# Expert weights copied side by side in device memory, and loaded in one transfer per tile

## The diff under test

Two new tensors in device memory hold, for each expert and each of 128 partitions, all its weights in one row: 512 numbers (w1 and both halves of w2) in layer 1, 384 in layer 2. SyncE fills the first by three transfers within device memory in the scan of layer 0, the second by two in the attention of layer 1. The weights on chip become one buffer with the same layout, and the transfers per tile go from two to one. Arithmetic, tiles and buffer depths stay.

```diff
@@ def l0_scan(..., later) @@
             def _(sp):
                 sp.dma_start(fast.tern_int[:, :], ternary_dram).then_inc(tern_in, 16)
...
                 sp.wait_ge(later_in, 32)
+                later.issue(sp, joined)
+                later.wait(sp, joined)
@@ new @@
+class Joined:
+
+    def __init__(self, nc, stage, experts, parts):
+        self.nc, self.stage = nc, stage
+        self.parts = parts
+        self.weights = nc.dram_tensor(f"{stage}_joined", (experts, P, sum(width for width, _ in parts)), F32, kind="Internal").ap()
+
+    def issue(self, sp, joined):
+        at = 0
+        for width, view in self.parts:
+            sp.dma_start(self.weights[:, :, at:at + width], view).then_inc(joined, 16)
+            at += width
+
+    def wait(self, sp, joined):
+        sp.wait_ge(joined, 16 * len(self.parts))
+
+
+def join_l1(nc, w1_dram, w2_dram):
+    w2 = w2_dram.rearrange("e (k p) d -> k e p d", p=P)
+    return Joined(nc, "l1e", E1, [(F1, w1_dram)] + [(D, w2[k]) for k in range(F1 // P)])
@@ class Experts @@
-        self.w1, self.w2 = sb("w1", [D, self.HELD, F1]), sb("w2", [P, self.HELD, F1 // P, D])
+        self.w = sb("w", [P, self.HELD, F1 + F1 // P * D])
+        self.w1, self.w2 = self.w[:, :, 0:F1], self.w[:, :, F1:].rearrange("p j (k d) -> p j k d", d=D)
...
-        sp.dma_start(self.w1[:, at, :], w1_dram[e].rearrange("o d f -> d (o f)")).then_inc(arrived, 16)
-        sp.dma_start(self.w2[:, at, :, :], w2_dram[e].rearrange("o (k p) d -> p (o k) d", p=P)).then_inc(arrived, 16)
+        sp.dma_start(self.w[:, at, :], self.joined.weights[e].rearrange("o p w -> p (o w)")).then_inc(arrived, 16)
...
@@ class Gated @@
-        self.wgu, self.wd = sb("wgu", [D, self.HELD, 2 * F2]), sb("wd", [F2, self.HELD, D])
+        self.w = sb("w", [P, self.HELD, 2 * F2 + D])
+        self.wgu, self.wd = self.w[:, :, 0:2 * F2], self.w[:, :, 2 * F2:]
...
-        sp.dma_start(self.wgu[:, at, :], wgu_dram[e].rearrange("o d f -> d (o f)")).then_inc(arrived, 16)
-        sp.dma_start(self.wd[:, at, :], wd_dram[e].rearrange("o f d -> f (o d)")).then_inc(arrived, 16)
+        sp.dma_start(self.w[:, at, :], self.joined.weights[e].rearrange("o p w -> p (o w)")).then_inc(arrived, 16)
...
```

More of the change, by code:

```diff
@@ L689, in _, with l0_scan @@
                     quantise(c)
-def l0_scan(core, fast, w_gate_dram, w_out_dram, ternary_dram, bias_dram):
+def l0_scan(core, fast, w_gate_dram, w_out_dram, ternary_dram, bias_dram, later):
     nc = core.nc
@@ L770, in sets_of @@
             return slice(0 if c else 1, 2 if c < LAST else 1)
+        joined = sem("joined")
         with nc.Block() as block:
@@ L1607, in l1_loads, with l1_attention @@
         ("kr", [DL, D], kr), ("qr", [DL, HD], qr), ("gain", [P, 2 * D], qk_gain.partition_broadcast(P))])
-def l1_attention(core, lat, route, experts):
+def l1_attention(core, lat, route, experts, later):
     nc = core.nc
@@ L1659, in l1_attention @@
         earlier, totals = (out_ps[:, :, :].rearrange("p t d -> p (t d)")[:, i * NT * E1:(i + 1) * NT * E1] for i in range(2))
+        joined = core.sem("l1a_joined")
         with nc.Block() as block:
@@ L1892, in _, with __init__ @@
                 finish(B - 1)
+class Joined:
[13 more added lines that the diff above has]
+    return Joined(nc, "l1e", E1, [(F1, w1_dram)] + [(D, w2[k]) for k in range(F1 // P)])
 class Experts:
     HELD = 10
-    def __init__(self, core, local, tiles, w1_dram, w2_dram, gamma_dram, beta_dram):
+    def __init__(self, core, local, tiles, joined, gamma_dram, beta_dram):
         def sb(n, shape):
             return local.enter_context(core.nc.sbuf_tensor(f"l1e_{n}", shape, F32))
-        self.drams = w1_dram, w2_dram, gamma_dram, beta_dram
-        self.w1, self.w2 = sb("w1", [D, self.HELD, F1]), sb("w2", [P, self.HELD, F1 // P, D])
+        self.joined, self.drams = joined, (gamma_dram, beta_dram)
+        self.w = sb("w", [P, self.HELD, F1 + F1 // P * D])
+        self.w1, self.w2 = self.w[:, :, 0:F1], self.w[:, :, F1:].rearrange("p j (k d) -> p j k d", d=D)
         self.gamma, self.beta = sb("gamma", [P, D]), sb("beta", [P, D])
@@ L1909, in load_affine @@
     def load_affine(self, sp):
-        gamma_dram, beta_dram = self.drams[2:]
+        gamma_dram, beta_dram = self.drams
         sp.dma_start(self.gamma[:, :], gamma_dram.partition_broadcast(P)).then_inc(self.affine_in, 16)
@@ L1914, in load @@
     def load(self, sp, route, j):
-        w1_dram, w2_dram = self.drams[:2]
         at, arrived = j % self.HELD, self.w_in if j < self.HELD else self.later_in[j - self.HELD]
         e = bass.ds(sp.value_load(route.expert[0:1, j:j + 1], min_val=0, max_val=E1 - 1), 1)
-        sp.dma_start(self.w1[:, at, :], w1_dram[e].rearrange("o d f -> d (o f)")).then_inc(arrived, 16)
-        sp.dma_start(self.w2[:, at, :, :], w2_dram[e].rearrange("o (k p) d -> p (o k) d", p=P)).then_inc(arrived, 16)
+        sp.dma_start(self.w[:, at, :], self.joined.weights[e].rearrange("o p w -> p (o w)")).then_inc(arrived, 16)
     def wait(self, pe, j):
         if j == 0:
-            pe.wait_ge(self.w_in, 32 * self.HELD)
+            pe.wait_ge(self.w_in, 16 * self.HELD)
         elif j >= self.HELD:
-            pe.wait_ge(self.later_in[j - self.HELD], 32)
+            pe.wait_ge(self.later_in[j - self.HELD], 16)
 def l1_experts(core, lat, route, experts):
@@ L2128, with __init__ @@
     HELD = 20
-    def __init__(self, core, local, tiles, wgu_dram, wd_dram):
+    def __init__(self, core, local, tiles, joined):
         def sb(n, shape, dtype=F32):
             return local.enter_context(core.nc.sbuf_tensor(f"l2e_{n}", shape, dtype))
-        self.drams = wgu_dram, wd_dram
-        self.wgu, self.wd = sb("wgu", [D, self.HELD, 2 * F2]), sb("wd", [F2, self.HELD, D])
+        self.joined = joined
+        self.w = sb("w", [P, self.HELD, 2 * F2 + D])
+        self.wgu, self.wd = self.w[:, :, 0:2 * F2], self.w[:, :, 2 * F2:]
         self.index, self.half = sb("index", [P, 1], I32), sb("half", [P, 2])
@@ L2143, in load @@
     def load(self, sp, route, j):
-        wgu_dram, wd_dram = self.drams
         at, arrived = j % self.HELD, self.w_in if j < self.HELD else self.later_in[j - self.HELD]
         e = bass.ds(sp.value_load(route.expert[0:1, j:j + 1], min_val=0, max_val=E2 - 1), 1)
-        sp.dma_start(self.wgu[:, at, :], wgu_dram[e].rearrange("o d f -> d (o f)")).then_inc(arrived, 16)
-        sp.dma_start(self.wd[:, at, :], wd_dram[e].rearrange("o f d -> f (o d)")).then_inc(arrived, 16)
+        sp.dma_start(self.w[:, at, :], self.joined.weights[e].rearrange("o p w -> p (o w)")).then_inc(arrived, 16)
     def wait(self, pe, j):
         if j == 0:
-            pe.wait_ge(self.w_in, 32 * self.HELD)
+            pe.wait_ge(self.w_in, 16 * self.HELD)
         elif j >= self.HELD:
-            pe.wait_ge(self.later_in[j - self.HELD], 32)
+            pe.wait_ge(self.later_in[j - self.HELD], 16)
 def l2_loads(core, local, wq, wkvr, wo, bo, bg, bgu, bd):
@@ L3128, in build @@
         core = Core(nc, stack)
+        joined1 = join_l1(nc, io["l1_w1"], io["l1_w2"])
+        joined2 = Joined(nc, "l2e", E2, [(2 * F2, io["l2_wgu"]), (D, io["l2_wd"])])
         with ExitStack() as local:
@@ L3131, in build @@
             l0_project(core, fast, io["x"], io["l0_act_scale"])
-            l0_scan(core, fast, io["l0_w_gate"], io["l0_w_o"], io["l0_ternary"], io["l0_bias"])
+            l0_scan(core, fast, io["l0_w_gate"], io["l0_w_o"], io["l0_ternary"], io["l0_bias"], joined1)
             l0_finish(core, fast)
@@ L3138, in build @@
             route = Route(core, local, "l1", E1, 1, D + 1, scratch(nc, "l1", NT + E1 - 1, 1, D + 1), (2, 4, 8, 9))
-            experts = Experts(core, local, route.tiles, io["l1_w1"], io["l1_w2"], io["l1_gamma"], io["l1_beta"])
+            experts = Experts(core, local, route.tiles, joined1, io["l1_gamma"], io["l1_beta"])
             loads = l1_loads(core, local, io["l1_dq"], io["l1_uq"], io["l1_dkv"], io["l1_ukv"], io["l1_kr"], io["l1_qr"],
@@ L3143, in build @@
             l1_project(core, lat, loads, io["l1_wo"], io["l1_router"])
-            l1_attention(core, lat, route, experts)
+            l1_attention(core, lat, route, experts, joined2)
             l1_experts(core, lat, route, experts)
@@ L3153, in build @@
                 route = Route(core, local, "l2", E2, 2, D + 2, scratch(nc, "l2", tiles, 2, D + 2), (2, 4, 8, 16, 17))
-                gated = Gated(core, local, tiles, io["l2_wgu"], io["l2_wd"])
+                gated = Gated(core, local, tiles, joined2)
                 loads = l2_loads(core, local, io["l2_wq"], io["l2_wkvr"], io["l2_wo"], io["l2_bo"], io["l2_bg"], io["l2_bgu"], io["l2_bd"])
```

## What the kernel has to compute

```python
# layer 1: 8 experts, each token goes to one
top_idx = jnp.argmax(gate_probs, axis=-1)
xe = jnp.einsum('ne,nd->end', onehot, x_flat)
he = jax.nn.gelu(jnp.einsum('end,edh->enh', xe, expert_w1), approximate=False)   # expert_w1: 8 x 128 x 256
ye = jnp.einsum('enh,ehd->end', he, expert_w2)                                   # expert_w2: 8 x 256 x 128
out_flat = jnp.einsum('end,ne->nd', ye, onehot) * top_val[:, None]
...
# layer 2: 16 experts, each token goes to two
top_vals, top_idx = jax.lax.top_k(logits, TOPK)
gu = jnp.einsum('th,ehf->tef', xt, Wgu) + bgu[None]                              # Wgu: 16 x 128 x 256
gate = jnp.minimum(gu[..., ::2], LIMIT)
up = jnp.clip(gu[..., 1::2], -LIMIT, LIMIT)
gated = (up + 1.0) * gate * jax.nn.sigmoid(gate * ALPHA)
out_e = jnp.einsum('tef,efh->teh', gated, Wd) + bd[None]                         # Wd: 16 x 128 x 128
out = jnp.einsum('teh,te->th', out_e, cw)
```

## The kernel as it stood

| What | Value |
|---|---|
| Median of 3 runs | 872.61 us (870.76 to 876.57) |
| Time of the profiled execution | 865.89 us |
| Span of the profile | 864.1 us |
| Mean granted TensorE clock | 0.875 |
| Busy: TensorE, VectorE, GpSimd, ScalarE | 77%, 72%, 42%, 40% |
| First weight transfers of layer 1 issued | 366.69 us |
| Tiles of layer 1 multiplied | about 521 to 550 us |
| Tiles of layer 2 multiplied | about 655 to 713 us |
| Last tile of layer 2 taken by VectorE | 712.69 us |
| VectorE then idle until the results land | 2.20 us, up to 724.70 us |
| Engine busy in an indirect transfer of GpSimd | 0.96 to 0.97 us |
| A pair of weight transfers, issue to issue | 1.6 us |
| Code fetches (instruction queues) | 84 packets, 1.11 MB |

### Its profile

How to read it: one execution, slowest core, us unless ns; L and a number is a source line. 1 busy time by engine, 2 the same in 40 slices (tenths; PEclk the granted TensorE clock), 3 DMA queues, 4 the chain that set the end, 5 groups by cost and what they waited for, 6 DMA issues and landing times. The chain is left out here.

```text
span 864.1 us, 19757 instructions
## 1 busy us (share of the span) xinstructions
PE 663.1 (77%) x7268; PEld 524.2 (61%) x7268; DVE 618.9 (72%) x1705; ACT 347.8 (40%) x820; POOL 365.8 (42%) x515
## 2 busy tenths in 40 slices
PE   5497999999976657899999988307687960795996
PEld 3286777777755445777777868305676850453685
DVE  6995577777757583877777765286645957798986
ACT  4843122222220255566666643115224630575421
POOL 4430344444440545455555505752773774020111
PEclk9787799999999595899999999757697975798999
DMA  3000000000000400040000114417568543100001
GB/s 59 1 0 13 3 3 3 3 3 3 3 2 3 83 1 6 2 129 11 9 6 9 47 35 132 146 43 120 139 166 217 165 145 113 37 0 2 1 19 31
DMA packets 61700, 41.32 MB, mean 48 GB/s; under 512 B 11904, under 2 KB 58064, under 8 KB 61616
## 3 DMA queue, kind: packets, MB, share of 16 engines
q1 hardware_dynamic: 57840, 32.43, 15.1%
q0 software_dynamic: 3776, 7.78, 2.5%
HBM read 26.72 MB, written 13.47 MB: 47 GB/s over the span
## 5 line engine op out<-in xcount | busy, mean ns | idle before, releaser
L1816 ACT ACTIVATE l1a_weights<-l1a_score,l1a_low_top 128x128 f32<-128x128 f32 (+1 forms) x256 | 90.2, 424 | 34.6 <-DVE l1a_low_top L1848 30.1
L1848 DVE TENSOR_REDUCE l1a_low_top<-l1a_score 128x2 f32<-128x512 f32 (+1 forms) x96 | 66.1, 688 | 48.8 <-PE l1a_score L1725 48.0
L1676 POOL TENSOR_TENSOR l1a_q_of<-l1a_q_rows,l_quad_of 128x1024 fp32r<-128x1024 f32 x32 | 59.9, 1893 | 36.6 <-ACT l1a_q_rows L1805 36.6
L1871 DVE COPY l1a_weightsT<-l1a_flip 128x512 f32<-128x512 f32 x96 | 65.3, 680 | 0.9 <-PE l1a_flip L1760 0.8
L1722 PE MATMUL l1a_score<-l1a_k_rows,l1a_q_of 128*128 128x128 f32 (+1 forms) x256 | 53.6, 314 | 11.9 <-ACT l1a_weights L1816 9.6
L1760 PE MATMUL l1a_flip<-eye,l1a_weights 128*128 128x128 f32 x384 | 59.7, 279 | 0.1
L1356 POOL DMA_INDIRECT l_done<-l2e_done,l2r_rows x47 | 45.8, 975 | 27.2 <-DVE l2e_done L2589 16.5
L1722 PEld LDWEIGHTS l1a_score<-l1a_k_rows,l1a_q_of 128*128 128x128 f32 x256 | 38.6, 203 | 26.7 <-ACT l1a_weights L1816 19.0
L1760 PEld LDWEIGHTS l1a_flip<-eye,l1a_weights 128*128 128x128 f32 x384 | 47.7, 146 | 3.3 <-issue 1.0
L2999 POOL TENSOR_TENSOR l3t_h<-l3t_level,l3t_scale 128x704 f32<-128x704 f32 x8 | 11.1, 1385 | 72.3 <-DVE l3t_level L3110 63.6
L925 POOL TENSOR_TENSOR l0s_shared<-l0s_own,l0s_grown 128x512 f32<-128x512 f32 x16 | 17.2, 1073 | 55.1 <-DVE l0s_by_tokens_in L1034 43.5
(11 more groups left out here) (574 smaller groups left out, 1977.4 us busy)
## 6 DMA issues: line engine op xcount, KB each, us to landing
l2e_wgu<-in_l_wgu SPq DMA_DIRECT2D x47, 128.0 KB, 2.1
l1e_w<-in_l_w SPq DMA_DIRECT2D x46, 128.0 KB, 2.1
l_rows<-l2r_rows SPq DMA_DIRECT2D x1, 3055.0 KB
l2e_wd<-in_l_wd SPq DMA_DIRECT2D x47, 64.0 KB, 2.0
l2e_mixed<-l_done SPq DMA_DIRECT2D x8, 256.0 KB, 4.9
l_rows<-l1r_rows SPq DMA_DIRECT2D x1, 1483.5 KB, 11.0
l2r_rows<-l_rows SPq DMA_DIRECT2D x1, 1105.0 KB
l2r_rows<-l_rows SPq DMA_DIRECT2D x1, 1040.0 KB, 7.4
```

The lines of the kernel that those rows point to most:

```text
L1676: nc.gpsimd.tensor_tensor(q_of[i][:, 4 * g:4 * g + 4, :], rep(q_rows[:, g, :], 1, 4), rep(lat.quad_of[:, 0, 0:4], 2, L), ALU.mult).then_in ...
L1816: last = nc.scalar.activation(weights[s % 2][:, n * width:(n + 1) * width], score[s % 2][:, n * width:(n + 1) * width], ACT.Exp, bias=low_ ...
L1848: nc.vector.tensor_reduce(low_top[:, s % 2, 0:len(heads)], score[s % 2][:, :].rearrange("p (h k) -> p h k", k=key_tiles * P), AX.X, ALU.ma ...
L1871: nc.vector.tensor_copy(weightsT[s % 4][:, :], flip[s % 2][:, :]).then_inc(moved, 1)
```

## Measured

The kernel needs nearly the same time, 0.42% less.

| | Kernel before | Changed kernel |
|---|---|---|
| Median, 20 runs each | 870.68 us (864.27 to 876.57) | 865.75 us (864.00 to 873.38) |
| Ratio, 95% interval | | 0.9958 (0.9940 to 0.9976) |
| Profiled execution | 865.89 us, span 864.1 | 864.79 us, span 863.2 |
| Mean granted TensorE clock of it | 0.875 | 0.875 |

The change counts as no difference at 2%, and 0.42% faster by its interval. The ratio goes by all runs of both kernels, whose means are 866.87 and 870.51 us; the two medians alone would give 0.9943. The forecast was 873.0 us with a range of 866 to 880, so the median lies 0.25 us under the range. The two profiled executions differ by 0.9 us in span.

A forecast was written before the change was run, and what follows sets the result against it. The prediction took GpSimd's indirect returns, 1.27 us per tile in layer 1, to end both expert stages, not TensorE's weight waits. It summed 872.6 - 0.5 (path gain) + 0.9 (copies' disturbance) = 873.0 us, range 866 to 880.

The forecast's parts named there:

- The saved waits are off the path: Both expert stages: GpSimd's returns end them, so removing most of TensorE's 10.0 us weight idle gains 0 to 1 us.
- TensorE was to finish the two stages 2 and 6 us earlier: Expert stages of layers 1 and 2: TensorE finishing 2 or 6 us earlier only lengthens GpSimd's backlog.
- VectorE's rounding of the last layer's weights only moves forward: End of layer 2's expert stage: the rounding moves forward, but VectorE already waits 2.2 us for the results.
- The copies cost 0 to 2 us, 0.9 in the sum: Scan and start of attention: copies last about 16 and 24 us, disturbing engines by 0 to 2 us; 0.9 summed.
- The rival that had copies hold up code fetches and small loads for 10 us: Scan and attention: copies delay fetches and loads ten times for about 1 us, giving 883 us; slower over 1%: 0.09.
- The starting point, and nothing for the scatter: Whole kernel: the sum starts at 872.6 us for the kernel before; the range is 866 to 880.
- the sum's own rise: Whole kernel: 0.5 us gained on the path and 0.9 us added for disturbance by the copies, from 872.6 to 873.0.
- No change: Whole kernel: no change that can be told, 873.0 us, with chance 0.85 for within 1%.

## Review

### Why the prediction was right on the path and wrong on the time

**The saved waits are off the path: right, and shown.** The prediction said that GpSimd, which sends each finished tile back by an indirect transfer at 1.27 us per tile, ends both expert stages, and that TensorE's 10.0 us of idle time on weights would only lengthen its backlog. With one transfer per tile and no copies at all, the waits were gone and the kernel took 869.06 us against 869.00, ratio 0.9998 (0.9969 to 1.0027). In the changed kernel TensorE finishes layer 2's tiles 11.9 us earlier, GpSimd's pace in layer 1 stays at 1.27 us, and VectorE waits 14.46 us for the results instead of 2.20. Leaving 8 returns out of the changed kernel shortened its stretch of returns by 10.3 us, and it took 856.68 us against 869.08 of the kernel before. This is the main cause of the small effect: a queue of returns that is fed all the time hides what the change saves. With the 8 returns left out of both kernels, the same change was worth 5.4 us in the traces, and 856.68 against 862.86 us in the medians.

The Trainium skill, "DMA: Bandwidth & Descriptors", section "SWDGE vs HWDGE vs iDMA", says that transfers issued from GpSimd have their descriptors computed by software on its cores. The trace agrees as far as it goes: GpSimd is busy for 0.96 to 0.97 us in most indirect transfers of 128 rows, with the weights loaded in one transfer or in two.

**TensorE was to finish the two stages 2 and 6 us earlier: too small, and without effect.** From its first to its last tile as VectorE takes them, layer 1 took 26.9 us before and 21.7 after, layer 2 took 53.9 and 42.6. The prediction counted only the idle time on weights, 2.8 and 7.2 us. The rest is TensorE's clock: the same matmuls were busy 24.0 and 46.2 us at granted clocks of 0.96 and 0.91, and 21.6 and 42.0 us at 1.00 in the changed kernel. Some of the lower clock of layer 1 lies at its first tiles, ahead of its late weights.

**VectorE's rounding of the last layer's weights only moves forward: right but for a side effect.** It began after the last tile, at 701.0 us instead of 713.0, and so all of it ran beside returns. Five returns in a row took 1.55, 1.18, 1.06, 1.05 and 1.06 us instead of 0.96. Before, two took 1.55 and 1.19. The returns of layer 2 took 61.54 us instead of 61.15, and about 0.3 of these 0.4 us are the longer returns beside the rounding. The prediction had no such term.

**The copies cost 0 to 2 us, 0.9 in the sum: no cost was seen.** With the copies alone the kernel took 867.81 us against 869.00, ratio 0.9986 (0.9956 to 1.0016), an interval that ends at a cost of 1.4 us. The first copies lie in the scan, which with its finish took 201.7 to 201.9 us without them and 201.4 to 202.1 us with them, in three executions of either sort without further clock drops. The copies of the attention landed 11.0 and 13.6 us after their issue, so they were over in some 14 us where the prediction estimated 24. The rival that had copies hold up code fetches and small loads for 10 us did not come about.

**The starting point, and nothing for the scatter: this step failed.** The sum began at 872.6 us, the median of three executions, and the low end of the range, 866, lay only 6.6 us under it. The same kernel had medians of 870.68 us in 20 runs, 869.00 in 35 and 869.08 in 23, and single runs from 863.7 to 876.6. The changed kernel's median was 865.75 us in one set and 868.16 us in the other. Of the 7.3 us between 873.0 and 865.75, the starting point makes 1.9, the sum's own rise 0.4, and the measured difference between the kernels 4.9. From 870.68 us the same range would have been 864.1 to 878.1 and held the result. No term stood for executions that TensorE's clock makes longer or shorter: in the two comparisons 6 of the 43 runs of the kernel before and 13 of the 32 of the changed one took less than 866 us.

**No change: wrong by the first comparison, and its cause is open.** The first ratio was 0.9958 with an interval clear of 1. The second, with the same two kernels, was 0.9980 (0.9948 to 1.0012). Put together, the means are 867.48 us of 32 runs and 869.97 us of 43, a ratio of 0.9971 (0.9956 to 0.9987), so a small gain of 0.1 to 0.4% is likely, though most of it comes from the first comparison. The change taken apart gave 0.9986 for the copies with the old loads, 0.9998 for the new loads without copies, 0.9990 for layer 1 alone and 0.9975 for layer 2 alone, and each interval holds 1; none of these finds the gain. The fastest execution was 863.7 us of the kernel before and 863.9 us of the changed one. So at their fastest the two kernels are alike, and the medians differ by how often fast executions came. (One execution with layer 2 alone changed took 861.5 us, faster than all of these.) Whether the change made them more frequent, or chance did, was not separated.

What varies from run to run is large beside the gain. Two executions of the changed kernel differed by 8.3 us in span, and 8.1 us of that arose in scan and projections, where the same instructions ran at granted clocks of 0.91 and 0.69 instead of 0.94 and 0.73. In its first 20 runs, those at a mean clock of 0.877 took 864.0 to 864.8 us and that at 0.863 took 873.4. The first two profiled executions, one of each kernel, differ by 0.9 us, but single stretches by more. The attention of layer 1 was 1.65 us shorter in the changed kernel: in the kernel before the clock dropped there ahead of the first expert weights, which were issued at 366.69 us. With the change in layer 2 alone, copies included, the same drop was there, so the copies do not take it away. The stretch up to the first return of layer 1 and the stretch of its returns were 0.6 us shorter each, as the kernel before had another clock drop at its first tiles. The last stretch, from the loads of layer 2's results to the next layer, was 1.2 us shorter; between the two stretches of returns 2.5 us were given back. One small path from the change to a gain was seen: with the old loads, a weight wait of 1.94 us and a clock drop together made GpSimd idle 0.4 us more. That this happens often enough to make the gain was not shown.

The records of the granted clock know only 1.0 and 0.5 of full speed. The same group of four matmuls of the attention took 1.12 us in the kernel before, at the lower level, and 0.66 us in the changed one:

```profile
361.68 1.12 PE L1722 MATMUL l1a_score<-l1a_k_rows,l1a_q_of 128*128 128x128 f32 x4
```
```profile
360.18 0.66 PE L1730 MATMUL l1a_score<-l1a_k_rows,l1a_q_of 128*128 128x128 f32 x4
```

The Trainium skill, "TensorE: Matmul & The Clock Gate", section "Part 1: The HAM clock gate", states that TensorE's clock is either 1.2 or 2.4 GHz and nothing between; the traces agree.

### What to carry to other kernels

Before a wait is counted as a gain, look for the engine that drains the stage: if its rows say that it waits for nothing once its first steps are over, faster feeding buys nothing until that queue is shortened. Test it by leaving out a few of its steps in both kernels; that also prices what the change will be worth later, here 5.4 us. Where executions of one kernel spread over 12 us with TensorE's clock, a median of three is no base for a range, and a gain of 0.4% should be asked for in a second comparison before a cause is sought.

### What the runs showed of the hardware beyond what was expected

GpSimd's indirect transfers grow longer beside some of VectorE's work. The kernel after, GpSimd and then VectorE:

```profile
703.11 0.96 POOL L1360 DMA_INDIRECT l_done<-l2e_done,l2r_rows  x1 [0.30 <-issue]
704.38 1.55 POOL L1360 DMA_INDIRECT l_done<-l2e_done,l2r_rows  x1 [0.30 <-issue]
706.23 1.18 POOL L1360 DMA_INDIRECT l_done<-l2e_done,l2r_rows  x1 [0.30 <-issue]
707.72 1.06 POOL L1360 DMA_INDIRECT l_done<-l2e_done,l2r_rows  x1 [0.30 <-issue]
```
```profile
705.06 0.74 DVE L2683 TENSOR_SCALAR l3q_wgrain<-l3q_wlevel 128x1120 int32<-128x1120 int32 x1
705.84 0.74 DVE L2684 TENSOR_SCALAR l3q_wgrain<-l3q_wgrain 128x1120 f32<-128x1120 f32 x1
706.62 1.33 DVE L2685 TENSOR_TENSOR l3q_wlevel<-l3q_wlevel,l3q_wgrain 128x1120 f32<-128x1120 f32 x1
```

Beside the two operations of one input (705.06 to 706.58 us) a return takes 1.55 and the next 1.18 us, and the kernel before has the same two at the same place in its rounding. Three more take 1.05 or 1.06 us, in part beside operations of two inputs. These are not shown to be the cause of that 0.1 us: the return at 703.11 us also runs in part beside such an operation (703.70 to 705.03 us) and takes 0.96, and one at 699.22 us, ahead of the rounding, takes 1.06. In the kernel before with 8 returns left out, VectorE's two last operations of the rounding took 2.27 us instead of 1.32 while GpSimd added results to x.

The Trainium skill, "SBUF — State Buffer", section "SBUF: two separate sides", states that GpSimd cannot write descriptors while VectorE runs an operation in a mode that uses the port pair they share. The 1.55 us beside the one-input operations, which take 0.74 us where those of two inputs of the same size take 1.33, agree with it.
